# All matmuls of a scan chunk as pairs of 128x64 column tiles

### What does this kernel compute?

```python
A_cs = jnp.cumsum(A_dt, axis=-1)
Lmat = jnp.exp(segsum(A_dt))                       # decays within a chunk
Gm = jnp.einsum('bclhn,bcshn->bclsh', Cc, Bc)
M = Gm * Lmat.transpose(0, 2, 3, 4, 1)
Y_diag = jnp.einsum('bclsh,bcshp->bclhp', M, X)
decay_states = jnp.exp(A_cs[..., -1:] - A_cs)
B_decay = Bc * decay_states.transpose(0, 2, 3, 1)[..., None]
states = jnp.einsum('bclhn,bclhp->bchpn', B_decay, X)
...
Y_off = jnp.einsum('bclhn,bchpn->bclhp', Cc, prev_states) * sdo[..., None]
y = (Y_diag + Y_off).reshape(b, L, H, P) + D_res
```

### What does the change do?

The products YO and ST and the three sums of a chunk, until now with 128 columns of weights, are each given as two matmuls with 64 columns of weights, which write the partitions 0 to 63 and 64 to 127 of the same bank, as YD does already. The sums' operands grow from 36 rows to 128; the rows added are filled with zeros from the padded constant, once, in the prologue. The number of matmuls of these lines doubles; waits and semaphores stay.

```diff
--- before.py
+++ after.py
@@ -41,7 +41,7 @@
 DFF = 1376
 FT = -(-DFF // P)
 KR = 24
-KS = KR + 12
+KS = P
 
 
 def wait(eng, sem, value):
@@ -1343,14 +1343,19 @@
                 def sum_decays(J, q, c):
 
                     for r in range(2):
-                        last = pe.matmul(banks(2 + r), sums_st[:, r, tok(c)], sums_mv[:, :, tok(c)],
-                                         start=True, stop=True)
+                        for h in range(2):
+                            t0 = c * P + h * HD
+                            last = pe.matmul(banks(2 + r)[h * HD:(h + 1) * HD, :], sums_st[:, r, t0:t0 + HD],
+                                             sums_mv[:, :, tok(c)], start=True, stop=True)
                     last.then_inc(s_d, 1)
 
                 def sum_starts(J, q, c):
 
                     wait(pe, s_eexp, done7(J, q, c - 1))
-                    pe.matmul(EB, half_st[:, :], sums_mv[:, :, tok(c)], start=True, stop=True).then_inc(s_e, 1)
+                    for h in range(2):
+                        last = pe.matmul(EB[h * HD:(h + 1) * HD, :], half_st[:, h * HD:(h + 1) * HD],
+                                         sums_mv[:, :, tok(c)], start=True, stop=True)
+                    last.then_inc(s_e, 1)
 
                 def hs_tile(J, q, i):
                     n = UT * q + i
@@ -1404,16 +1409,20 @@
                             pe.wait_ge(s_state, done7(J, q, c))
                             wait(pe, s_t1, done7(J, q, c - 1))
                             for i in range(UP):
-                                last = pe.matmul(YO[:, tok(i)], state[s][:, tok(i)], b[:, i, 1, :],
-                                                 start=True, stop=True)
+                                for r in range(2):
+                                    x0 = i * P + r * HD
+                                    last = pe.matmul(YO[r * HD:(r + 1) * HD, tok(i)], state[s][:, x0:x0 + HD],
+                                                     b[:, i, 1, :], start=True, stop=True)
                             last.then_inc(s_yo, 1)
                         else:
                             pe.wait_ge(s_tev, tile4(J, q, UP))
                         if c < NC - 1:
                             pe.wait_ge(s_xdec, done7(J, q, c + 1))
                             for i in range(UP):
-                                last = pe.matmul(ST[:, tok(i)], b[:, i, 0, :], xdec[s][:, tok(i)],
-                                                 start=True, stop=True)
+                                for r in range(2):
+                                    n0 = r * HD
+                                    last = pe.matmul(ST[n0:n0 + HD, tok(i)], b[:, i, 0, n0:n0 + HD],
+                                                     xdec[s][:, tok(i)], start=True, stop=True)
                             last.then_inc(s_s, 1)
                         if c + 1 < NC:
                             pe.wait_ge(s_dexp, done8(J, q, c) + 1)
```

### Where does the old version spend its time?

How to read it: one execution, slowest core, us unless ns; L and a number is a source line. 1 busy time by engine, 2 the same in 40 slices (tenths; PEclk the granted TensorE clock), 3 DMA queues, 4 the chain that set the end, 5 groups by cost and what they waited for, 6 DMA issues and landing times. The chain is left out here.

```text
span 2102.8 us, 30966 instructions
## 1 busy us (share of the span) xinstructions
PE 1959.5 (93%) x10944; PEld 1552.6 (74%) x10944; DVE 1535.2 (73%) x1739; ACT 1128.5 (54%) x1456; POOL 616.8 (29%) x404
## 2 busy tenths in 40 slices
PE   6899999999999999999999999999998999878997
PEld 5677777777777777777777777777776777656886
DVE  7667787679767876887679758885878587975236
ACT  4445565556555655566456545754665467532223
POOL 2423252225222521252135213530343044310001
PEclk9999999999999999999999999999999999988999
DMA  3454332333233222422333233323322332331122
GB/s 97 134 166 134 124 115 62 101 133 104 72 94 136 89 82 93 142 90 79 93 115 108 87 100 106 103 94 102 111 97 92 106 116 82 101 100 36 51 65 91
DMA packets 101735, 210.59 MB, mean 100 GB/s; under 512 B 14512, under 2 KB 40752, under 8 KB 101616
## 3 DMA queue, kind: packets, MB, share of 16 engines
q1 hardware_dynamic: 99104, 204.32, 30.6%
q0 software_dynamic: 2512, 4.46, 0.7%
HBM read 191.70 MB, written 17.04 MB: 99 GB/s over the span
## 5 line engine op out<-in xcount | busy, mean ns | idle before, releaser
L58 PE MATMUL psum<-xT_hi,w_hi 128*128 128x512 f32 x1336 | 543.3, 407 | 23.7 <-DVE w_lo L988 9.2
L59 PE MATMUL psum<-xT_lo,w_hi 128*128 128x512 f32 x1336 | 523.6, 392 | 0.0
L60 PE MATMUL psum<-xT_hi,w_lo 128*128 128x512 f32 x1336 | 523.3, 392 | 0.0
L1296 POOL TENSOR_TENSOR hsc<-hb,cpar 128x1024 f32<-128x1024 f32 x64 | 137.3, 2146 | 714.9 <-ACT hb L1081 714.9
L1184 DVE SCALAR_TENSOR_TENSOR hb<-psum,cpar,hb 128x1023 f32<-128x1023 f32 x189 | 242.2, 1282 | 140.3 <-ACT hb L1062 135.8
L58 PEld LDWEIGHTS psum<-xT_hi,w_hi 128*128 128x128 f32 x1336 | 251.9, 189 | 105.5 <-issue 36.9
L60 PEld LDWEIGHTS psum<-xT_hi,w_lo 128*128 128x128 f32 x1336 | 251.7, 188 | 55.3
L59 PEld LDWEIGHTS psum<-xT_lo,w_hi 128*128 128x128 f32 x1336 | 252.3, 189 | 47.1
L66 PE MATMUL psum<-w_hi,g_hi 128*128 128x512 f32 x512 | 212.0, 414 | 34.1 <-DVE g_lo L1233 33.9
L1155 DVE TENSOR_TENSOR m_t<-m_t,bcg 128x1024 f32<-128x1024 f32 x128 | 206.0, 1609 | 15.8 <-ACT m_t L1016 15.3
L1011 ACT ACTIVATE psum<-psum 128x1024 f32<-128x1024 f32 x128 | 129.5, 1012 | 163.8 <-PE psum L1346 163.8
(11 more groups left out here) (142 smaller groups left out, 3251.6 us busy)
## 6 DMA issues: line engine op xcount, KB each, us to landing
bcg<-bcg_scratch SPq DMA_DIRECT2D x128, 768.0 KB, 4.4
w_raw<-w_main SPq DMA_DIRECT2D x256, 256.0 KB, 2.6
w_raw<-w_ffn SPq DMA_DIRECT2D x22, 256.0 KB, 2.6
w_raw<-w_down SPq DMA_DIRECT2D x22, 256.0 KB, 2.6
w_raw<-w_bcdt SPq DMA_DIRECT2D x17, 256.0 KB, 3.1
bcg_scratch<-hb SPq DMA_DIRECT2D x8, 512.0 KB, 3.2
bcg_scratch<-pb_st SPq DMA_DIRECT2D x8, 512.0 KB, 3.4
bcg_scratch<-pg_st SPq DMA_DIRECT2D x8, 512.0 KB, 4.6
```

The costliest lines, as they stand in the source:

```text
L58: pe.matmul(out, w_hi[:, w], x_hi[:, kc, cols], start=(kc == 0), stop=False)
L59: pe.matmul(out, w_hi[:, w], x_lo[:, kc, cols], start=False, stop=False)
L60: last = pe.matmul(out, w_lo[:, w], x_hi[:, kc, cols], start=False, stop=(kc == KC - 1))
L1296: pool.tensor_tensor(hsc[:, 4 * q + i, :], hb[i % 2][:, :], cpar[:, 4 * q + i, TAPS + 1:TAPS + 2].to_broadcast([P, L]), ALU.mult).then_inc ...
```

### How long did it take before?

| what | value |
|---|---|
| time, median of 3 runs | 2099.38 us (2091.67 to 2102.12) |
| span of the profiled execution | 2102.8 us |
| mean granted TensorE clock | 0.980 |
| PE busy (matmuls) | 1959.5 us, 93% |
| PEld busy (weight loads) | 1552.6 us, 74% |
| DVE busy (VectorE) | 1535.2 us, 73% |
| ACT busy (ScalarE) | 1128.5 us, 54% |
| POOL busy (GpSimd) | 616.8 us, 29% |

### Did it help?

New time over old: 1.0052, so slower.

The changed kernel takes 2109.93 us (median; 2102.56 to 2113.45) against 2097.45 us of the kernel before in the same series: 1.0052 times as long, with a 95% interval of 1.0037 to 1.0067. It became 0.5% slower.

What follows compares the result with a forecast made beforehand. The prediction took TensorE and VectorE to bound the chunk stages almost equally. Its terms summed to 1.9 us a unit, 30 us for 16 units; some 40% of it, 13 us, gave 2086 us, range 2058 to 2112 us.

Steps and rivals of the forecast that it cites:

- the drains around the sums: Between the sums and YD, and between YD and YO: idle from shape changes goes, about 0.1 and 0.17 us each.
- Column tiles of YO and ST: In the chunk stages: YO and ST, 0.97 us each, become 0.12 us shorter each, as YD's loads show.
- the drain ahead of it: Where YO follows a gate half: the change adds one drain of 0.17 us, five times a unit.
- VectorE as the second bound: In the chunk stages: DVE is as busy as PE, so only some 40% of the gain, 13 us, counts.
- The way to the slower side: In the sums: the two 512-column tiles don't overlap, 74 us less the gain of 30, about 2143 us; slower: chance 0.18.

### Why was the prediction wrong?

**The main cause.** The change made the chunks faster by the order that was forecast, and the head of TensorE's loop over the norm groups slower by more. TensorE's program has the first of the eight norm groups unrolled and the other seven as a loop. The column tiles double the number of matmuls and weight loads of their lines, 540 instructions more in the unrolled first group, which moves the loop's head to a few instructions before the end of a 16384-byte block of the instruction fetch. At each of the six returns TensorE runs three matmuls, stops for 1.8 to 2.4 us, and then runs at the lower of its two clock levels for a while: 3.3 to 5.3 us a return, 24.7 us in all by the traces, against 21.6 us gained in the chunks (13.5 of them in chunk stages in which the clock doesn't fall). Two runs show from both sides that the place of the head does it. The changed kernel with 32 idle instructions more ahead of the loop took 2085.68 us instead of 2109.93; the kernel before, with 28 such instructions and nothing of the change, took 2122.11 us instead of 2099.15. That the stop is a wait for the next block is inferred: an instruction transfer begins 0.4 us after the head's first matmul, and the profile shows nothing else that TensorE waits for.

**The step that failed.** The prediction's sum held only the chunk: 1.9 us a unit, 30 us for 16 units, of which VectorE would leave 13, so 2086 us. It had no term for what twice the instructions do outside the chunk; that term measured 24 us. The trace of before showed the place: PE waited at the loop's head for 6.3 us in 6 gaps with no releaser, and the instruction queue had moved 1.65 MB. With that one term taken away, by the idle instructions, the change gives 2085.68 us, which is what the sum had said. That agreement is in part luck. Of the sum's 30 us, 27 were to come from YO and ST (14 x 0.12 us a unit), which alone as tiles left the kernel at 2103.13 us; 3 were to come from the drains around the sums, and the sums alone as tiles brought it to 2085.41 us.

**Column tiles of YO and ST, 0.12 us less each** (the output from the old state and the state's increment). Right for ST: 0.99 to 0.87 us, but only where the sums behind it are tiles too; with whole sums it takes 0.98 us. For YO it holds behind YD (0.11 us less), where the shape doesn't change. Behind a gate half of the gate projection, five times a unit, YO with the drain ahead of it became 0.13 us longer (1.12 to 1.24 us), where the prediction had 0.05 (0.17 more for the drain, 0.12 less for YO). So YO and ST alone as tiles are worth nothing: 41.4 against 41.3 us in a chunk stage in which the clock doesn't fall.

**The drains around the sums, 0.1 us a chunk.** The prediction expected the stop to go that lies between the sums of the decays and the diagonal products YD, which were column tiles already. Right in kind, too small in weight: 0.31 to 0.21 us from the third sum to YD, and YD itself 0.05 us shorter. In the stages in which the clock doesn't fall, the sums alone as column tiles give 8.5 of the 13.5 us of the whole change. In the profiled execution their stages are 19.5 us shorter, because the clock fell behind TensorE's wait for the state in none of the 8 second units, against 7 before, about 1.6 us each time. In all ten timed executions with the sums alone as tiles the granted clock was 0.981 to 0.987 (median 0.986), against 0.979 to 0.987 (median 0.982) for the kernel before. Why the clock stays up more often there was not isolated.

**VectorE as the second bound, 40% of the gain.** About right in size: in the stages in which the clock doesn't fall the change gives 13.5 of the 30 us, 45%. The other 8 of the 21.6 us are falls of the clock that the profiled execution of the changed kernel doesn't have, and the sum had no term for them. The reason is right only for half of the units. In a second unit VectorE became busy for 31.63 of 32 us, and 0.6 us were gained; in a first unit TensorE stayed the busier engine (busy for 31.55 of 32 us, VectorE for 29.24), and still only 1.05 of the 1.9 us were gained, partly because of YO behind the gate halves. VectorE's waits for YD fell from 31.2 to 11.7 us.

**The way to the slower side.** The prediction feared that the 512-column tiles of a sum would run one after the other, for 74 us. They run side by side: 0.44 us for the first two sums in both kernels. The kernel became slower by another way.

**What stays open.** The medians differ by 12.5 us, the two profiled executions by 4.4; stage by stage only the second is explained. The profiled execution of before is long for its kernel (2102.8 us; 2091.9 to 2103.6 in 19 timed ones, where the shortest has a granted clock of 0.987 and the longest 0.980). This points to the number of falls of the clock, but where the clock fell in the executions without a trace is not on record.

### What carries over to other kernels?

A change that adds instructions moves everything behind it among the blocks in which instructions are fetched, and a loop's head that lands just before a block's end pays a stop at each return, here 1.8 to 2.4 us and about as much at the lower clock; so look for gaps with no releaser at the head of a loop, and before judging such a change run it once more with a few idle instructions ahead of the loop. Make small matmuls between column-tiled ones take the same tile shape: here the three sums alone were worth 0.6%, and the wide products around them nothing by themselves. Compare stage by stage, and set apart the stages in which the clock fell: a gain of 13.5 us, a loss of 24 us and a varying number of falls of 1.6 us each stood behind a difference of half a per cent.

### What did the runs show that was not expected?

- The gap at a loop's return has two parts. One of 0.9 to 1.1 us at the branch was there in every return of the kernel before. The other, 1.7 to 2.4 us, comes three matmuls later. The Trainium skill, "Runtime: NRT & Kernel Launch", section "Instruction fetch mechanics", says that a taken branch breaks the sequential prefetch and can force a fetch of the target. The traces agree as far as they go: at the six returns of the kernel before an instruction transfer begins 2.6 to 2.7 us before the head's first matmul and TensorE stops for 0.9 to 1.1 us, while at the first entry, without a branch backward, it doesn't stop. They add a second stop of 1.7 to 2.4 us where three matmuls lie between the target and, as inferred, its block's end.
- The first part can grow too. With YO and ST alone as tiles it was 2.5 to 3.2 us at five of six returns, and there two instruction transfers began 4.4 to 4.1 us before the head's first matmul, instead of one 2.7 us before. With the sums alone as tiles it was 2.5 us at one return of six, again with two transfers (4.5 and 4.3 us before). That the loop's end then lies just behind a block's start was not tried as the cause.
- A stop of 1.7 to 2.4 us at the loop's head, with 0.7 to 1.2 us just before it, was followed by the lower clock at all six returns of the changed kernel, and at five of six in the kernel before with its loop moved by 28 instructions; at the sixth the head's first 48 matmuls took 13.8 instead of 15.3 to 15.6 us. In the changed kernel they took 15.2 to 17.2 us. Without the stop and the 11.7 us that they take otherwise, 1.6 to 3.2 us are left for the lower clock. So the dip costs about as much as the stop, and it doesn't follow every time.
